# Expert groups of two 128-row halves, each with its own expert, in a fused cross-attention and mixture-of-experts kernel

## The chip, the cores and the metric

The kernel runs on one core of a Trainium2 chip. The metric is device time in microseconds (us), from the first to the last instruction of a launch with what lies around it. The kernel before took 2078.9 us (median of three runs, 2078.42 to 2081.09).

The core has five engines with an instruction stream each: TensorE (PE) multiplies matrices, VectorE (DVE), ScalarE (ACT) and GpSimd (POOL) work element by element, and SyncE (SP) issues transfers. Each stream has a sequencer in front of the engine. [...]

## The reference

The inputs are 32 sequences of 256 tokens with 256 features, and a context of the same shape. All is float32.

```python
# x, context: (32, 256, 256)
x = x + bidirectional_cross_attention(layernorm(x), context)   # 8 heads of 64, output projection and bias
h = layernorm(x).reshape(8192, 256)
probs = softmax(h @ gate_w.T)                   # 16 experts
topk_w, topk_idx = top_k(probs, 4)              # 4 experts per token, weights divided by their sum
for each token and each of its 4 experts e:
    act = silu(h @ w1[e]) * (h @ w3[e])         # 256 -> 128
    out += weight * (act @ w2[e])               # 128 -> 256
x = x + out
```

Every token goes to 4 of 16 experts, so 32768 rows have to pass through the expert weights. How many rows an expert gets is known only when the router has run.

## The kernel before, in words

Stage A (from the start to about 1490 us) loops over the 32 sequences: projections, attention, layer norms, router. For every token it writes four copies of its normalised row into the DRAM tensor `x_rows`, one into the region of each chosen expert (`send`, line 515, indirect transfers that POOL issues). `base` counts on the chip how full each region is.

Between the stages DVE makes a plan (lines 1013 to 1034): from the counts it works out how many groups each expert needs, and for each group number the expert and the first row. PE transposes the two lists into one row each, and DVE copies them into `table_row` (line 113), a table of two lists on one partition from which the engines later read single numbers into registers. Meanwhile SP and ACT write pad rows behind the last row of each expert's region (`pad_experts`, line 381), so that the last, partly filled group of an expert holds harmless rows that are sent to a dump area.

The expert stage (`stage_b`, line 356) works on groups of 256 rows of one expert. 32768 / 256 = 128 full groups and one more for each of 16 experts, to cover the partly filled ones, make 144; all 144 are worked on whatever the counts are. Eight groups stand unrolled at the start, then a loop of 16 iterations with 8 groups each, then eight unrolled at the end. Each group goes through a pipeline that is written out by hand:

- SP reads the group's first row from `table_row` into a register and loads 256 rows into one of eight buffers `xg` (`load_group`, line 447). It loads a buffer again only when the outputs of the group eight places earlier have been sent (`y_sent`).
- PE transposes the rows (`p_xt`, line 1368); ACT and DVE split the transposed rows into a high and a low part (`xgT_hi`, `xgT_lo`).
- PE multiplies them with gate and up weights (`p_gu`, line 1379): for each half `n` of 128 rows and each half `k` of the features three products (high by high, high by low, low by high), 12 matrix multiplications.
- ACT and DVE form `gated`; PE transposes it (`p_at`, line 1389), ACT and DVE split it, and PE multiplies with the down weights (`p_y`, line 1397), 6 multiplications. ACT copies the result out, POOL sends it to `y_rows` by an indirect transfer for each half.

The body `group(j, r)` of PE (line 1359) does, in this order: transposes of group j+1, `p_gu` of group j, `p_at` of group j-1, `p_y` of group j-2. The weights of all 16 experts lie in SBUF, and which expert's weights a multiplication reads is given by a register. `expert_of` (line 1354) fills it from `table_row` with an instruction that reads memory (TENSOR_LOAD in the trace) and register operations around it. For `p_y`, and for each half `k` of `p_gu`, further register operations turn the expert number into addresses. In the first two bodies of an iteration the expert of group j-2 is read a second time, since its register belonged to the iteration before. All this stands in PE's one instruction stream, between the matrix instructions.

After the stage SP loads `y_in`, and DVE forms the weighted sums (line 1073) until the end.

Of the kernel before, what the change touches and what calls it, by code (L numbers as in the profile page):

```python
# [33 lines left out]
def spread(ap, axis, shape):  # L34

    return ap.unsqueeze(axis).to_broadcast(shape)
# [9 lines left out]
def xattn_moe_kernel(nc, x, ctx, Wq1, Wk1, Wv1, Wq2, Wk2, Wv2, alpha_attn, Wout, bout,  # L46
# [13 lines left out]
    SCALE = HEAD_DIM ** -0.5  # L60
    TOKENS = B * S
    TT = TOKENS // P
    GROUP = 2 * P

    REGION = TOKENS + GROUP
    ROW = D + 4

    GROUPS = TOKENS * TOP_K // GROUP + E
    MOST = TOKENS // GROUP
    DUMP = TOKENS * TOP_K  # L70
    PIECE = KT * INNER
    LOADS = 8
    Z_AHEAD = 24
    TC = -(-GROUPS // P)
    assert B > E + 2 and S == 2 * P and D == 2 * P and INNER == 4 * P and I == P and B >= 4 and B % 4 == 0
    assert math.frexp(SCALE)[0] == 0.5
    assert GROUPS % LOADS == 0 and GROUPS >= 3 * LOADS
    ROUTER_STEPS = 20

    x_rows = nc.dram_tensor("x_rows", [E * REGION + E * GROUP, ROW], F32, kind="Internal").ap()  # L80
    y_rows = nc.dram_tensor("y_rows", [DUMP + 2 * E * GROUP, D], F32, kind="Internal").ap()
    mid_rows = nc.dram_tensor("mid_rows", [TOKENS, D], F32, kind="Internal").ap()
    pad_image = nc.dram_tensor("pad_image", [E * GROUP, ROW], F32, kind="Internal").ap()

    with ExitStack() as stack:
        def sb(name, shape, dt=F32, stack=stack):
# [33 lines left out]
        with ExitStack() as a:  # L120

            wp = [sb("wp_hi", [P, 6, KT, INNER], F32R, a), sb("wp_lo", [P, 6, KT, INNER], F32R, a)]
            qT = [[sb(f"qT{d}_{part}", [P, PAIRS, S], F32R, a) for part in ("hi", "lo")] for d in range(2)]
            kT = [[sb(f"kT{d}_{part}", [P, PAIRS, S], F32R, a) for part in ("hi", "lo")] for d in range(2)]
            val = [sb(f"val{d}", [P, ST, INNER], stack=a) for d in range(2)]
            rowsT = [[sb(f"rowsT{i}_{part}", [P, KT, S], F32R, a) for part in ("hi", "lo")] for i in range(2)]
            gate_rows = sb("gate_rows", [E, D], stack=a)
            rows = sb("rows", [P, ST, D], stack=a)

            x_in = sb("x_in", [P, ST, D], stack=a)
            x_res = sb("x_res", [P, ST, D], stack=a)
            x_mid = sb("x_mid", [P, ST, D], stack=a)
            probs = [sb(f"probs{i}", [P, 2, ST, S], stack=a) for i in range(2)]
            probsT = [sb(f"probsT{i}", [P, 2, ST, S], stack=a) for i in range(2)]
            attnT = sb("attnT", [P, PAIRS, S], stack=a)
            routed = sb("routed", [P, ST, TOP_K, ROW], stack=a)
            moeT = [sb("moeT_hi", [P, KT, S], F32R, a), sb("moeT_lo", [P, KT, S], F32R, a)]
            middle_slot = sb("middle_slot", [P, PIECE], stack=a)[:, :]
            pad_target = sb("pad_target", [P, 2 * E, 2, ROW - D], I32, a)  # L140
# [230 lines left out]

        def fill_pad(eng, to_rows, first, n):

            to = to_rows[first:first + GROUP, :].rearrange("(n p) d -> p n d", p=P)
            eng.dma_start(to[:, :, 0:D], spread(bias[:, :], 1, [P, 2, D])).then_inc(pads_filled, 16)
            eng.dma_start(to[:, :, D:ROW].bitcast(I32), pad_target[:, n, :, :],
                          allow_slow_non_contiguous=True).then_inc(pads_filled, 16)

        FILLED = 64 * E
# [1 line left out]
        def pad_experts(eng, experts):  # L381

            for e in experts:
                row = eng.value_load(base_i[0:1, e:e + 1], min_val=e * REGION, max_val=e * REGION + TOKENS)
                eng.dma_start(x_rows[bass.ds(row, GROUP), :],
                              pad_image[e * GROUP:(e + 1) * GROUP, :]).then_inc(pads_sent, 16)

        @block.sync
        def _(sp):  # L390
# [35 lines left out]
            sp.wait_ge(consts_set, 7)  # L426
            for e in range(E):
                iteration(1 + e, True, True)
                fill_pad(sp, x_rows, E * REGION + e * GROUP, E + e)
                fill_pad(sp, pad_image, e * GROUP, e)  # L430
# [14 lines left out]
            sp.wait_ge(table_set, 1)  # L445

            def load_group(j, r):
                row = sp.value_load(table_row[0:1, 0, bass.ds(j, 1)], min_val=0, max_val=E * REGION + (E - 1) * GROUP)
                sp.dma_start(xg[r][:, :, 0:D + 1],
                             x_rows[bass.ds(row, GROUP), 0:D + 1].rearrange("(n p) d -> p n d", p=P)).then_inc(xg_in[r], 16)  # L450

            for r in range(LOADS):
                load_group(r, r)
# [33 lines left out]
        def _(pool):  # L487
            for t in (ident, before, ones, routed):
# [8 lines left out]
            pool.iota(pad_target[:, :, :, :], [[GROUP, 2 * E], [P, 2], [0, ROW - D]], base=DUMP, channel_multiplier=1).then_inc(consts_set, 1)  # L497
            pool.memset(mhalf[:, :], -0.5).then_inc(consts_set, 1)
            for t, pattern, start, mult in (
                    (expert[:, :], [[1, E]], 0, 0),  # L500
                    (region[:, :], [[REGION, E]], 0, 0),
                    (base[:, :], [[REGION, E]], 0, 0),
                    (target[:, :, :], [[P * TOP_K, ST], [1, TOP_K]], 0, TOP_K),
                    (fills[:, :], [[GROUP, MOST]], 0, 0),
                    (tri[:, :, :], [[1, E], [-1, E]], 0, 0),
                    (group_no[:, :], [[P, TC]], 0, 1)):
                pool.iota(t, pattern, base=start, channel_multiplier=mult,
# [253 lines left out]
        def _(dve):  # L761
# [269 lines left out]
            planned(dve.scalar_tensor_tensor(table[:, 0, :], tstart[:, :], float(GROUP), trow[:, :], ALU.mult, ALU.add))  # L1031
            assert n_steps[0] == PLAN
            dve.wait_ge(table_t, 1)
            dve.tensor_copy(flat(table_row[:, :, :]), p_x[0:1, 0:2 * TC * P]).then_inc(table_set, 1)

            late_pieces(LATE_AHEAD, LATE)
# [41 lines left out]
        def _(pe):  # L1079
# [263 lines left out]
            stage_a(pe, iteration)  # L1343

            pe.wait_ge(plan_step, PLAN)
            for v in range(2):
                for c in range(TC):
                    mm = pe.transpose(p_x[0:1, (v * TC + c) * P:(v * TC + c + 1) * P], table[:, v, c:c + 1], ident[:, :])
            mm.then_inc(table_t, 1)
            pe.wait_ge(table_set, 1)  # L1350
            pe.wait_ge(middle_hi, MIDDLE)
            pe.wait_ge(late_lo, LATE)

            def expert_of(j):
                return pe.value_load(table_row[0:1, 1, bass.ds(j, 1)], min_val=0, max_val=E - 1)

            experts = {}

            def group(j, r):
# [10 lines left out]
                if exists(j):  # L1370
# [4 lines left out]
                    for n in range(2):  # L1375
                        m = 0
                        for k in range(KT):
                            for h, a in PASSES:
                                mm = pe.matmul(p_gu[:, i, n, :], xgT[i][h][:, n, k, :],  # L1379
                                               wgu[a][:, bass.ds(experts[r], 1), k, :, :].rearrange("p e g i -> p (e g i)"),  # L1380
                                               start=(m == 0), stop=(m == 5))
                                m += 1
                    mm.then_inc(gu_done, 1)
# [7 lines left out]
                if exists(j - 2):  # L1391
# [3 lines left out]
                    for n in range(2):  # L1395
                        for m, (h, a) in enumerate(PASSES):
                            mm = pe.matmul(p_y[:, i, n, :], actT[i][h][:, n, :],  # L1397
                                           wdn[a][:, bass.ds(experts[(r - 2) % LOADS], 1), :].rearrange("p e d -> p (e d)"),
                                           start=(m == 0), stop=(m == 2))
                    mm.then_inc(down_done, 1)  # L1400

            def xg_loads(j, r):

                return 16 // LOADS * (j - r % LOADS) + 16

            stage_b(pe, group, before=1, after=2)

# [24 lines left out]
```

## Time and profile before

| what | value |
|---|---|
| median of three runs | 2078.9 us |
| profiled execution, its own time | 2082.6 us |
| its span, first to last instruction | 2080.8 us |
| PE busy | 1866.5 us, 90% of the span |
| DVE busy | 1395.6 us, 67% |
| ACT busy | 1247.3 us, 60% |
| POOL busy | 1224.3 us, 59% |
| mean granted TensorE clock | 0.955 of full speed |

[...] Stage A fills the span to about 1490 us, the plan and the pads follow, the expert stage runs from about 1534 to 1958 us, and the weighted sums take the rest. A busy share of PE is not a measure of peak, since the multiplications overlap in the engine; the start times of successive ones show the pace.

### The profile page before, as it was taken

To read this page: it belongs to the slowest core of one execution; us is meant where nothing else is said; L and a number is where in the kernel's file an instruction comes from. 1 tells how busy PE (TensorE), PEld (TensorE's weight loads), DVE (VectorE), ACT (ScalarE), POOL (GpSimd) and SP (SyncE) were. 2 spreads that over 40 slices of the span, in tenths; PEclk is the share of its full clock that TensorE was granted. 3 is DMA by queue.
4 is the path that set the end of the run, shared out by engine and by line. 5 is a ranking of instruction groups with operands and counts; after the bars stand their busy time and mean duration, and the time that the engine had idled before them with its cause. 6 is when DMAs were issued, how large, how long until landed. Compare 5 with 4: busy or idle time off the path is not lost.

```text
span 2080.8 us, 52464 instructions
## 1 busy us (share of the span) xinstructions
PE 1866.5 (90%) x15782; PEld 1649.6 (79%) x15783; DVE 1395.6 (67%) x3205; ACT 1247.3 (60%) x3605; POOL 1224.3 (59%) x1683
## 2 busy tenths in 40 slices
PE   5899999999999999999999999999659999999600
PEld 4688888888888888888888888888449999999600
DVE  4376776666677666677776677766556666666598
ACT  3666667666667666666766666666425565556300
POOL 2266666666666667666666666667546666666500
PEclk9899999999999999999999999999869999999855
DMA  3312111112111111111111111111568666666599
GB/s 114 107 48 66 46 51 46 54 51 67 53 51 46 48 51 54 51 36 41 36 46 42 50 36 41 36 43 41 155 188 264 202 179 183 186 177 185 192 411 361
DMA packets 159062, 214.92 MB, mean 103 GB/s; under 512 B 24480, under 2 KB 131632, under 8 KB 158768
## 3 DMA queue, kind: packets, MB, share of 16 engines
q1 hardware_dynamic: 123952, 132.08, 21.2%
q0 software_dynamic: 26112, 71.86, 9.3%
q10 hardware_dynamic: 8960, 10.52, 1.5%
q8 instruction: 18, 0.29, 0.1%
q14 instruction: 20, 0.16, 0.0%
HBM read 117.28 MB, written 101.38 MB: 105 GB/s over the span
## 4 chain that ended last, share of the span: by engine, by line
PE 78%; DVE 7%; DMA 6%; POOL 3%; issue 3%; ACT 2%; SPq 0%; DVEq 0%; POOLq 0%; ACTq 0%
PE p_av L1199 11%; PE p_pt L1179 10%; PE p_gu L1379 10%; PE p_s L1162 10%; PE p_s L1103 9%; PE p_x L1103 5%; PE p_y L1397 4%; PE p_x L1232 4%; DVE z_ahead L1073 4%; PE p_s L1113 3%; DMA x_rows<-routed,slot_i 3%; PE p_xt L1368 3%; PE p_av L1103 2%; PE p_pt L1103 2%; POOL x_rows L518 1%
## 5 line engine op out<-in xcount | busy, mean ns | idle before, releaser
L526 POOL TENSOR_TENSOR probs<-probs,inv 128x256 f32<-128x256 f32 x1024 | 596.5, 613 | 378.8 <-DVE inv L885 378.1
L631 ACT ACTIVATE probs<-p_s,nmx 128x256 f32<-128x256 f32 x1024 | 473.1, 483 | 59.3 <-PE p_pt L1179 42.1
L878 DVE TENSOR_REDUCE nmx<-p_s 128x4 f32<-128x1024 f32 x256 | 312.1, 1219 | 142.4 <-PE p_s L1162 142.4
L573 POOL DMA_INDIRECT y_rows<-y_out,xg x288 | 276.2, 959 | 159.6 <-issue 102.9
L518 POOL DMA_INDIRECT x_rows<-routed,slot_i x256 | 262.3, 1024 | 148.9 <-DVE target L870 88.9
L1179 PE MATMUL p_pt<-ident,probs 128*128 128x128 f32 x2048 | 292.5, 279 | 6.6 <-POOL probs L526 4.1
L1199 PE MATMUL p_av<-probsT,val 128*64 128x256 f32 x2048 | 256.1, 390 | 8.7 <-DVE probsT L773 6.2
L1179 PEld LDWEIGHTS p_pt<-ident,probs 128*128 128x128 f32 x2048 | 229.9, 142 | 39.8 <-issue 9.2
L619 ACT COPY probsT<-p_pt 128x512 f32<-128x512 f32 x256 | 151.3, 591 | 166.6 <-PE p_pt L1179 166.6
L631 ACT ACTIVATION_READ_ACCUMULATOR probs<-p_s,nmx 128x1 f32 x1024 | 219.6, 214 | 0.0
L1199 PEld LDWEIGHTS p_av<-probsT,val 128*64 128x64 f32 x2048 | 135.8, 138 | 84.6 <-issue 23.8
L773 DVE COPY probsT<-p_pt 128x512 f32<-128x512 f32 x256 | 175.9, 687 | 37.3 <-PE p_pt L1179 34.6
L1379 PE MATMUL p_gu<-wgu_hi,xgT_hi 128*128 x576 | 175.5, 305 | 7.4 <-DVE gated L1047 6.0
L1162 PE MATMUL p_s<-kT_hi,qT_hi 64*128 64x256 f32 x1024 | 159.7, 308 | 7.7 <-ACT probs L631 6.3
L1379 PE MATMUL p_gu<-wgu_hi,xgT_lo 128*128 x576 | 163.2, 283 | 0.0
L1379 PE MATMUL p_gu<-wgu_lo,xgT_hi 128*128 x576 | 162.1, 281 | 0.0
L1103 PE MATMUL p_s<-rowsT_hi,wp_hi 128*128 128x256 f32 x512 | 152.2, 297 | 0.0
L1059 DVE TENSOR_TENSOR xgT_lo<-p_xt,xgT_hi 128x512 fp32r<-128x512 f32 x144 | 99.6, 692 | 73.5 <-ACT xgT_hi L749 73.5
L1162 PE MATMUL p_s<-kT_lo,qT_hi 64*128 64x256 f32 x1024 | 145.9, 282 | 0.0
L1162 PE MATMUL p_s<-kT_hi,qT_lo 64*128 64x256 f32 x1024 | 145.2, 280 | 0.0
L1103 PE MATMUL p_s<-rowsT_lo,wp_hi 128*128 128x256 f32 x512 | 144.5, 282 | 0.0
L1103 PE MATMUL p_s<-rowsT_hi,wp_lo 128*128 128x256 f32 x512 | 144.4, 282 | 0.0
(194 smaller groups left out, 4945.3 us busy)
## 6 DMA issues: line engine op xcount, KB each, us to landing
xg<-x_rows SPq DMA_DIRECT2D x144, 257.0 KB, 3.3
y_in<-y_rows SPq DMA_DIRECT2D x32, 1024.0 KB, 8.3
rows<-in_ctx_dram SPq DMA_DIRECT2D x32, 256.0 KB, 2.7
x_in<-in_x_dram SPq DMA_DIRECT2D x32, 256.0 KB, 2.8
mid_rows<-x_mid SPq DMA_DIRECT2D x32, 256.0 KB, 2.2
z_ahead<-mid_rows SPq DMA_DIRECT2D x24, 256.0 KB
out_dram<-z_ahead ACTq DMA_DIRECT2D x24, 256.0 KB, 8.4
y_rows<-y_out,xg POOLq DMA_INDIRECT x288
```

The lines of the kernel that those rows point to most:

```text
L518: pool.indirect_dma_start(x_rows, bass.IndirectOffsetOnAxis(ap=slot_i[:, t, k:k + 1], axis=0), routed[:, t, k, :], None).then_inc(rows_sen ...
L526: pool.tensor_tensor(pr[:, h, t, :], pr[:, h, t, :], rc[:, g:g + 1].to_broadcast([P, S]), ALU.mult).then_inc(normed_p, 1)
L573: pool.indirect_dma_start(y_rows, bass.IndirectOffsetOnAxis(ap=xg[r][:, i, D:D + 1].bitcast(I32), axis=0), y_out[r % 4][:, i, :], None).th ...
L619: act.copy(flat(probsT[u % 2][:, 0, :, :]), p_pt[:, 0, :]).then_inc(pt_out_a, 1)
L631: act.activation(probs[u % 2][:, h, t, :], p_s[:, 2 * (u % 2) + h, t * S:(t + 1) * S], ACT.Exp, bias=nmx[u % 2][:, g:g + 1], accum_out=sum ...
L773: dve.tensor_copy(flat(probsT[u % 2][:, 1, :, :]), p_pt[:, 1, :]).then_inc(pt_out_b, 1)
L878: dve.tensor_reduce(nmx[i][:, :], p_s[:, 2 * i:2 * i + 2, :].rearrange("p h (t k) -> p (h t) k", t=ST), AX.X, ALU.max, negate=True).then_i ...
L1103: mm = pe.matmul(proj_bank(n)[:, j * S:(j + 1) * S], wp[a][:, w, k, c:c + P], rowsT[w // 3][r][:, k, :], start=(i == 0), stop=(i == 5))
L1162: mm = pe.matmul(p_s[:, 2 * d + h, t * S:(t + 1) * S], qT[d][q][r:r + HEAD_DIM, p, t * P:(t + 1) * P], kT[d][k][r:r + HEAD_DIM, p, :], sta ...
L1179: mm = pe.transpose(p_pt[:, h, k * S + t * P:k * S + (t + 1) * P], probs[u % 2][:, h, t, k * P:(k + 1) * P], ident[:, :])
L1199: mm = pe.matmul(p_av[r:r + HEAD_DIM, 0:S], val[d][:, k, c:c + HEAD_DIM], probsT[u % 2][:, h, k, :], start=(d == 0 and k == 0), stop=(d == ...
L1379: mm = pe.matmul(p_gu[:, i, n, :], xgT[i][h][:, n, k, :], wgu[a][:, bass.ds(experts[r], 1), k, :, :].rearrange("p e g i -> p (e g i)"), st ...
```

## The change

A group is still 256 rows, but it is made of two halves of 128 rows, and each half has its own expert and its own first row. The plan is made in halves: 32768 / 128 + 16 = 272 halves, so 136 groups; the loop has 15 iterations in place of 16. Pads are 128 rows per expert in place of 256. SP reads two first rows and issues two loads of 128 rows per group. PE reads two experts per group, and each half's multiplications take the address of that half's expert. The two lists of the plan are three columns of 128 long in place of two, and are transposed into two PSUM banks and copied by two instructions.

```diff
-    GROUP = 2 * P
-    REGION = TOKENS + GROUP
+    HALF = P
+    REGION = TOKENS + HALF
...
-    GROUPS = TOKENS * TOP_K // GROUP + E
-    MOST = TOKENS // GROUP
+    HALVES = TOKENS * TOP_K // HALF + E
+    GROUPS = HALVES // 2
+    MOST = TOKENS // HALF
...
-    TC = -(-GROUPS // P)
+    TC = -(-HALVES // P)
...
         def pad_experts(eng, experts):
             for e in experts:
                 row = eng.value_load(base_i[0:1, e:e + 1], min_val=e * REGION, max_val=e * REGION + TOKENS)
-                eng.dma_start(x_rows[bass.ds(row, GROUP), :],
-                              pad_image[e * GROUP:(e + 1) * GROUP, :]).then_inc(pads_sent, 16)
+                eng.dma_start(x_rows[bass.ds(row, HALF), :],
+                              pad_image[e * HALF:(e + 1) * HALF, :]).then_inc(pads_sent, 16)
...
             def load_group(j, r):
-                row = sp.value_load(table_row[0:1, 0, bass.ds(j, 1)], min_val=0, max_val=E * REGION + (E - 1) * GROUP)
-                sp.dma_start(xg[r][:, :, 0:D + 1],
-                             x_rows[bass.ds(row, GROUP), 0:D + 1].rearrange("(n p) d -> p n d", p=P)).then_inc(xg_in[r], 16)
+                for n in range(2):
+                    row = sp.value_load(table_row[0:1, 0, bass.ds(2 * j + n, 1)], min_val=0,
+                                        max_val=E * REGION + (E - 1) * HALF)
+                    sp.dma_start(xg[r][:, n, 0:D + 1], x_rows[bass.ds(row, HALF), 0:D + 1]).then_inc(xg_in[r], 16)
...
-            dve.tensor_copy(flat(table_row[:, :, :]), p_x[0:1, 0:2 * TC * P]).then_inc(table_set, 1)
+            for v, bank in ((0, p_x), (1, p_av)):
+                dve.tensor_copy(table_row[:, v, :], bank[0:1, 0:TC * P]).then_inc(table_set, 1)
...
             def expert_of(j):
-                return pe.value_load(table_row[0:1, 1, bass.ds(j, 1)], min_val=0, max_val=E - 1)
+                return [pe.value_load(table_row[0:1, 1, bass.ds(2 * j + n, 1)], min_val=0, max_val=E - 1) for n in range(2)]
...
-                                               wgu[a][:, bass.ds(experts[r], 1), k, :, :].rearrange("p e g i -> p (e g i)"),
+                                               wgu[a][:, bass.ds(experts[r][n], 1), k, :, :].rearrange("p e g i -> p (e g i)"),
...
-                                           wdn[a][:, bass.ds(experts[(r - 2) % LOADS], 1), :].rearrange("p e d -> p (e d)"),
+                                           wdn[a][:, bass.ds(experts[(r - 2) % LOADS][n], 1), :].rearrange("p e d -> p (e d)"),
```

```order
L1368 MATMUL p_xt<-ident,xg 128x128 x3
L1355 ISA
L1355 TENSOR_LOAD table_row
L1355 ISA x2
L1373 REGISTER_ALU
L1379 ISA [waits act_set,xgT_lo_set]
L1379 MATMUL p_gu<-wgu_hi,xgT_hi 128x256
L1379 REGISTER_ALU
L1379 MATMUL p_gu<-wgu_lo,xgT_hi 128x256
L1379 MATMUL p_gu<-wgu_hi,xgT_lo 128x256
L1379 ISA
```

And the same place of the changed kernel:

```order
L1372 MATMUL p_xt<-ident,xg 128x128 x3
L1359 ISA
L1359 TENSOR_LOAD table_row
L1359 ISA x3
L1359 TENSOR_LOAD table_row
L1359 ISA x2
L1377 REGISTER_ALU
L1383 ISA [waits act_set,xgT_lo_set]
L1383 MATMUL p_gu<-wgu_hi,xgT_hi 128x256
L1383 REGISTER_ALU
L1383 MATMUL p_gu<-wgu_lo,xgT_hi 128x256
```

One reading of the table has become two, four register operations and memory reads more. After these rows the pair of an ISA and a REGISTER_ALU row stands twice per group at `p_gu` before (once for each half of the features), and four times in the changed kernel.

The second place is `p_y` in the same body, on PE. Before:

```order
L1397 ISA [waits y_set,actT_lo_set]
L1397 MATMUL p_y<-wdn_hi,actT_hi 128x256
L1397 REGISTER_ALU
L1397 MATMUL p_y<-wdn_lo,actT_hi 128x256
L1397 MATMUL p_y<-wdn_hi,actT_lo 128x256
L1397 MATMUL p_y<-wdn_hi,actT_hi 128x256
```

And in the changed kernel:

```order
L1401 ISA [waits y_set,actT_lo_set]
L1401 MATMUL p_y<-wdn_hi,actT_hi 128x256
L1401 REGISTER_ALU
L1401 MATMUL p_y<-wdn_lo,actT_hi 128x256
L1401 MATMUL p_y<-wdn_hi,actT_lo 128x256
L1401 ISA
L1401 MATMUL p_y<-wdn_hi,actT_hi 128x256
L1401 REGISTER_ALU
```

The second half of 128 rows has its own pair of register operations; before, it used the address of the first. The number of matrix multiplications in a body is the same. In the unrolled groups the single ISA row ahead of a TENSOR_LOAD and the REGISTER_ALU row at line 1373 (1377) are missing in both kernels, since the group's number is a constant there.

The third place is SP, which loads the rows of a group in the loop. Before:

```order
L24 REGISTER_ALU
L448 ISA [waits xg_t,y_sent2]
L448 TENSOR_LOAD table_row
L448 ISA x2
L449 ISA
L449 DMA xg<-x_rows 128x2x257
```

And in the changed kernel:

```order
L24 REGISTER_ALU
L451 ISA [waits xg_t,y_sent2]
L451 TENSOR_LOAD table_row
L451 ISA x2
L453 ISA
L453 DMA xg<-x_rows 128x257
L451 ISA
L451 TENSOR_LOAD table_row
L451 ISA x2
L453 ISA
L453 DMA xg<-x_rows 128x257
```

The wait stands once per group as before; the table is read twice and two transfers of half the size are issued.

## Rows read from the trace of the kernel before

**Rows 1.** The page: the chain that ended last, by engine.
```profile
PE 78%; DVE 7%; DMA 6%; POOL 3%; issue 3%; ACT 2%; SPq 0%; DVEq 0%; POOLq 0%; ACTq 0%
```
**Rows 2.** Busy time by engine, expert stage: us, busy (instructions), clock, DMA share, GB/s.
```profile
1560.00:1940.00 380.00, 372.35 (x3131) 364.69 (x3130) 243.79 (x523) 225.03 (x522) 249.96 (x261) 1.00 0.66 196
```
**Rows 3.** Instructions of lines 1368 and 1397: ns min/median/max, first and last start.
```profile
L1368 PE MATMUL p_xt<-ident,xg x576: 271/273/474, 1534.3 to 1950.3; 128*128 128x128 f32 x192
...
L1397 PE MATMUL p_y<-wdn_hi,actT_lo x288: 277/281/287, 1545.2 to 1957.8; 128*128 x144
```
**Rows 4.** Line 360, the loop's branch, on PE's sequencer; columns as in rows 3.
```profile
L360 PEldq FUSED_REGOPS  x16: 68/68/73, 1558.1 to 1908.4; - x16
...
L360 PEldq ALU_OP  x16: 32/32/32, 1582.5 to 1931.1; - x16
L360 PEldq COMPARE_BRANCH  x16: 76/208/221, 1582.6 to 1931.2; - x16
```
**Rows 5.** Timeline of PE: start us, duration; the first gate/up multiplication of two successive groups.
```profile
1704.65 0.37 PE L1379 MATMUL p_gu<-wgu_hi,xgT_hi 128*128 x1
...
1707.44 0.36 PE L1379 MATMUL p_gu<-wgu_hi,xgT_hi 128*128 x1
```
**Rows 6.** PE's sequencer from 1703.55 to 1705.60 us, by line; last row: from 1705.60.
```profile
L1355 PEldq FUSED_REGOPS  x2: 46/98/151, 1703.6 to 1704.1; - x2
L1355 PEldq TENSOR_LOAD <-table_row x1: 302/302/302, 1703.7 to 1703.7; - x1
L1355 PEldq SEQ_ASSERT  x1: 18/18/18, 1704.3 to 1704.3; - x1
...
L1373 PEldq ALU_OP  x1: 32/32/32, 1704.3 to 1704.3; - x1
...
L1379 PEldq FUSED_REGOPS  x2: 46/46/46, 1704.5 to 1704.8; - x2
L1379 PEldq ALU_OP  x2: 32/32/32, 1704.7 to 1704.9; - x2
...
L1397 PEldq FUSED_REGOPS  x1: 46/46/46, 1705.3 to 1705.3; - x1
L1397 PEldq ALU_OP  x1: 32/32/32, 1705.4 to 1705.4; - x1
...
L43 PEldq EVENT_SEMAPHORE  x4: 51/51/51, 1704.4 to 1705.5; - x4
...
L1355 PEldq FUSED_REGOPS  x2: 46/98/151, 1705.6 to 1706.1; - x2
```
**Rows 7.** Waits of PE's weight loads, 1600 to 1940 us: total, times, longest.
```profile
PEld p_gu L1379 <- issue: 10.4, 20, 1.1
```
**Rows 8.** Line 1355, the table readings of the whole stage; columns as in rows 3.
```profile
L1355 PEldq TENSOR_LOAD <-table_row x180: 295/306/836, 1535.8 to 1956.3; - x180
```
**Rows 9.** Timelines of POOL, PE, SP and DVE before the stage; last: busy times as in rows 2.
```profile
1516.53 7.91 POOL L518 DMA_INDIRECT x_rows<-routed,slot_i  x1 [0.30 <-issue]
...
1534.33 1.09 PE L1368 MATMUL p_xt<-ident,xg 128*128 128x128 f32 x4 [18.33 <-DMA xg<-x_rows]
...
1531.51 8.37 SPq L449 DMA_DIRECT2D xg<-x_rows  x8
...
1510.66 0.69 DVE L1017 TENSOR_TENSOR over<-count,fills 128x512 f32<-128x512 f32 x1
...
1518.00:1520.00 2.00, 0.00 (x0) 0.00 (x0) 2.00 (x2) 0.00 (x0) 2.00 (x1) 0.50 1.05 385
```
**Rows 10.** Waits of SP, 1558 to 1931 us; columns as in rows 7.
```profile
SPq L448 <- DMA y_rows<-y_out,xg: 181.6, 105, 3.7
```
**Rows 11.** Timeline of PE, busy times from 1470.6 us, and the chain's first expert group.
```profile
1469.52 0.28 PE L1243 MATMUL p_pt<-wgate,moeT_hi 128*128 128x32 f32 x1 [1.38 <-DVE moeT_lo L976]
...
1470.60:1473.90 3.30, 3.30 (x16) 1.63 (x16) 0.75 (x4) 1.93 (x8) 2.33 (x4) 0.50 1.02 292
...
1536.91 2.92 PE p_gu L1379 x12
```

More of the change, by code:

```diff
@@ L73, in xattn_moe_kernel @@
     Z_AHEAD = 24
-    TC = -(-GROUPS // P)
+    TC = -(-HALVES // P)
     assert B > E + 2 and S == 2 * P and D == 2 * P and INNER == 4 * P and I == P and B >= 4 and B % 4 == 0
     assert math.frexp(SCALE)[0] == 0.5
-    assert GROUPS % LOADS == 0 and GROUPS >= 3 * LOADS
+    assert HALVES % 2 == 0 and GROUPS % LOADS == 0 and GROUPS >= 3 * LOADS
     ROUTER_STEPS = 20
-    x_rows = nc.dram_tensor("x_rows", [E * REGION + E * GROUP, ROW], F32, kind="Internal").ap()
-    y_rows = nc.dram_tensor("y_rows", [DUMP + 2 * E * GROUP, D], F32, kind="Internal").ap()
+    x_rows = nc.dram_tensor("x_rows", [E * REGION + E * HALF, ROW], F32, kind="Internal").ap()
+    y_rows = nc.dram_tensor("y_rows", [DUMP + 2 * E * HALF, D], F32, kind="Internal").ap()
     mid_rows = nc.dram_tensor("mid_rows", [TOKENS, D], F32, kind="Internal").ap()
-    pad_image = nc.dram_tensor("pad_image", [E * GROUP, ROW], F32, kind="Internal").ap()
+    pad_image = nc.dram_tensor("pad_image", [E * HALF, ROW], F32, kind="Internal").ap()
     with ExitStack() as stack:
@@ L139, in xattn_moe_kernel @@
             middle_slot = sb("middle_slot", [P, PIECE], stack=a)[:, :]
-            pad_target = sb("pad_target", [P, 2 * E, 2, ROW - D], I32, a)
+            pad_target = sb("pad_target", [P, 2 * E, ROW - D], I32, a)
             small = lambda name, shape, dt=F32: sb(name, shape, dt, a)
@@ L372, in fill_pad @@
         def fill_pad(eng, to_rows, first, n):
-            to = to_rows[first:first + GROUP, :].rearrange("(n p) d -> p n d", p=P)
-            eng.dma_start(to[:, :, 0:D], spread(bias[:, :], 1, [P, 2, D])).then_inc(pads_filled, 16)
-            eng.dma_start(to[:, :, D:ROW].bitcast(I32), pad_target[:, n, :, :],
+            to = to_rows[first:first + HALF, :]
+            eng.dma_start(to[:, 0:D], bias[:, :]).then_inc(pads_filled, 16)
+            eng.dma_start(to[:, D:ROW].bitcast(I32), pad_target[:, n, :],
                           allow_slow_non_contiguous=True).then_inc(pads_filled, 16)
@@ L428, in _ @@
                 iteration(1 + e, True, True)
-                fill_pad(sp, x_rows, E * REGION + e * GROUP, E + e)
-                fill_pad(sp, pad_image, e * GROUP, e)
+                fill_pad(sp, x_rows, E * REGION + e * HALF, E + e)
+                fill_pad(sp, pad_image, e * HALF, e)
             with sp.Fori(1 + E, B - 1) as b:
@@ L444, in _ @@
             sp.wait_ge(pads_sent, 16 * E)
-            sp.wait_ge(table_set, 1)
+            sp.wait_ge(table_set, 2)
             def load_group(j, r):
-                row = sp.value_load(table_row[0:1, 0, bass.ds(j, 1)], min_val=0, max_val=E * REGION + (E - 1) * GROUP)
-                sp.dma_start(xg[r][:, :, 0:D + 1],
-                             x_rows[bass.ds(row, GROUP), 0:D + 1].rearrange("(n p) d -> p n d", p=P)).then_inc(xg_in[r], 16)
+                for n in range(2):
+                    row = sp.value_load(table_row[0:1, 0, bass.ds(2 * j + n, 1)], min_val=0,
+                                        max_val=E * REGION + (E - 1) * HALF)
+                    sp.dma_start(xg[r][:, n, 0:D + 1], x_rows[bass.ds(row, HALF), 0:D + 1]).then_inc(xg_in[r], 16)
             for r in range(LOADS):
@@ L496, in _ @@
                                base=0, pattern=[[1, P]], channel_multiplier=-1).then_inc(consts_set, 1)
-            pool.iota(pad_target[:, :, :, :], [[GROUP, 2 * E], [P, 2], [0, ROW - D]], base=DUMP, channel_multiplier=1).then_inc(consts_set, 1)
+            pool.iota(pad_target[:, :, :], [[HALF, 2 * E], [0, ROW - D]], base=DUMP, channel_multiplier=1).then_inc(consts_set, 1)
             pool.memset(mhalf[:, :], -0.5).then_inc(consts_set, 1)
@@ L503, in _ @@
                     (target[:, :, :], [[P * TOP_K, ST], [1, TOP_K]], 0, TOP_K),
-                    (fills[:, :], [[GROUP, MOST]], 0, 0),
+                    (fills[:, :], [[HALF, MOST]], 0, 0),
                     (tri[:, :, :], [[1, E], [-1, E]], 0, 0),
@@ L1030, in _ @@
             dve.tensor_scalar(table[:, 1, :], texp[:, :], float(E - 1), None, ALU.min)
-            planned(dve.scalar_tensor_tensor(table[:, 0, :], tstart[:, :], float(GROUP), trow[:, :], ALU.mult, ALU.add))
+            planned(dve.scalar_tensor_tensor(table[:, 0, :], tstart[:, :], float(HALF), trow[:, :], ALU.mult, ALU.add))
             assert n_steps[0] == PLAN
             dve.wait_ge(table_t, 1)
-            dve.tensor_copy(flat(table_row[:, :, :]), p_x[0:1, 0:2 * TC * P]).then_inc(table_set, 1)
+            for v, bank in ((0, p_x), (1, p_av)):
+                dve.tensor_copy(table_row[:, v, :], bank[0:1, 0:TC * P]).then_inc(table_set, 1)
             late_pieces(LATE_AHEAD, LATE)
@@ L1345, in _ @@
             pe.wait_ge(plan_step, PLAN)
-            for v in range(2):
+            for v, bank in ((0, p_x), (1, p_av)):
                 for c in range(TC):
-                    mm = pe.transpose(p_x[0:1, (v * TC + c) * P:(v * TC + c + 1) * P], table[:, v, c:c + 1], ident[:, :])
+                    mm = pe.transpose(bank[0:1, c * P:(c + 1) * P], table[:, v, c:c + 1], ident[:, :])
             mm.then_inc(table_t, 1)
-            pe.wait_ge(table_set, 1)
+            pe.wait_ge(table_set, 2)
             pe.wait_ge(middle_hi, MIDDLE)
@@ L1402, in xg_loads @@
             def xg_loads(j, r):
-                return 16 // LOADS * (j - r % LOADS) + 16
+                return 32 // LOADS * (j - r % LOADS) + 32
             stage_b(pe, group, before=1, after=2)
```

## The prediction

> **What bounds the kernel now.** I began with the page's chain of the work that ended last: PE holds 78% of it [rows 1]. Whatever spares PE work can pay, and whatever makes PE wait costs in full. The change touches the expert stage, so I next read where that stage begins and ends. The first transposes `p_xt` start at 1534.3 us, the last `p_y` multiplication at 1957.8 [rows 3]: 423.5 us for 144 groups. [...] The stage is bound by PE. The timeline gives its pace where nothing disturbs it: the first `p_gu` of two successive groups at 1704.65 and 1707.44, so 2.79 us for the matrix work of one group [rows 5]. The loop's branches, 16 of them from 1582.6 to 1931.2 [rows 4], give 348.6 / 15 = 23.24 us per iteration of eight groups, or 2.905 per group; 8 x 2.79 = 22.3, so 0.9 us per iteration is lost.
>
> The last thing to read is what the profile does not count as busy: the register work in PE's own stream. Between 1703.55 and 1705.60 the sequencer does exactly the 15 operations of one group's body, and the next body begins at 1705.6 [rows 6]. There it had just fallen behind at the start of an iteration and was catching up, so this is its pace when it waits for nothing: 2.05 us per body. The 15 durations sum to 46 + 302 + 151 + 18 (table reading) + 32 + 2 x 78 (`p_gu`) + 78 (`p_y`) + 4 x 51 (waits) = 987 ns. The other 1063 ns lie between the operations, 71 ns for each. Matrix instructions that are handed on between them lengthen it little: the same 71 ns covers them. So the sequencer needs 2.05 us per group where PE needs 2.79, and the difference hides it. At the start of an iteration, with a branch and two more table readings, the cover is thin: PE's weight loads wait there on "issue" 20 times in 340 us, up to 1.1 us [rows 7].
>
> **The change part by part.** Matrix work per group is unchanged, and 8 of 144 groups go. At the present pace that is worth 8 x 2.905 = 23.2 us.
>
> Against it stands the register work, which grows in every body. A second table reading adds 517 ns of durations in four operations: 517 + 4 x 71 = 0.80 us. Three more address pairs (two at `p_gu`, one at `p_y`) add 3 x (78 + 2 x 71) = 0.66 us [rows 6]. Together 1.46, so the body becomes 2.05 + 1.46 = 3.51 us. That is more than the 2.79 of the matrix work: the cover is gone, and PE's stream becomes bound by its sequencer. PE can't do the rest of its queue meanwhile, since the next multiplications stand behind the register work in the same stream. No other engine is late at that pace: POOL, the busiest, has 250 us of 380 at 2.9 us per group.
>
> From below, the added work costs nothing if the 71 ns between operations shrink when more of them follow one another; that is a rival below. From above, a table reading took up to 836 ns, with a median of 306 [rows 8]. If every second one took 836, the body would grow by 0.53 us, 72 us over 136 groups. I take 302, because the long ones can stand behind a full queue of matrix work, and in the changed kernel that queue runs empty.
>
> [...] By shown durations alone the added work would be 517 + 3 x 78 = 0.75 us, the body 2.80, and the sum that of the rival that hides it.
>
> An iteration of the loop: 8 x 3.51 = 28.1; the two bodies that read the experts of an earlier group again now read 2 x 2 numbers, 4 x 0.80 = 3.2; the branch with 32 + 208 + 68 ns [rows 4] and three gaps is 0.5. Sum 31.8 us. Fifteen iterations take 477, where the loop before took 1931.3 - 1558.1 = 373.2 [rows 4]. That is +104.
>
> The unrolled groups lack one operation of 46 ns ahead of each table reading and one of 32: a body is 3.51 - 2 x 0.117 - 0.103 = 3.17 us. At the end, eight bodies and four repeated readings (0.68 each) make 28.1, and I add 4.2 for the two trailing bodies; before, the stretch from 1931.3 to 1957.8 took 26.5. That is +6. At the head, SP issued eight loads in 8.4 us [rows 9], 1.1 for each, so the second group's two loads end 2.2 us after the first's; then eight bodies follow, two of them lighter. I take 28 us for 23.8 before: +4.
>
> The start of the stage gains. Its first transposes waited 18.33 us for the rows [rows 9], and these waited for POOL's last sends. One send took 7.91 us, in a stretch where the DMA engines were full (share 1.05) [rows 9]: 16 pad transfers of 256 rows each went at the same time. With half the bytes the stall can shrink to about 1 us or stay as it is; against it stands the second load of the first group, 1.1 us. The bounds are -7 and +1; I take -5, since the full stretch is most of the cause. The plan's work on 64 columns in place of 32 doubles an operation of 0.69 us [rows 9] and the reduction after it, 1.4 us, beside the sends, which end later; if the sends ended first, it would cost that 1.4.
>
> SP issues two loads per group, about 2.3 us with its waits beyond that; it waited 182 of 373 us in the loop [rows 10], so it keeps up with 3.5 us per group. Stage A and the weighted sums keep their instructions; halved pads and one more transpose cost nothing that PE's chain sees.
>
> Sum: +104 + 6 + 4 - 5 = +109. The profiled execution took 2082.6 us, so 2191.6; it lies 3.7 above the median of the runs, so the forecast is 2188 us.
>
> **The rivals.** *The register work stays hidden (not slower).* Price and place: the loop bodies. It decides at 2.79 - 2.05 = 0.74 us of added work per body; below that PE stays at 2.79, and only the gains are left: 2082.6 - 23.2 - 5 - 3.7 = 2051 us. For it: bodies in the middle of an iteration run at 2.79 as if the register work were free, and shown durations alone add just 0.75. Against it: the catching-up body repeats every 2.05 us though PE's next work was at hand.
>
> [...]
>
> [...]
>
> **How the numbers follow.** Sequencer-bound: 0.74, with 2165 to 2210 as its own range. Falling clock at iteration starts: 0.10, 2213. Half clock: 0.03, 2409. Hidden: 0.08, 2051. Partly hidden, a body between 2.8 and 3.5 us: 0.05, around 2120. The forecast is 2188. The range 2150 to 2225 takes in the forecast's unknowns (start -7 to +1, longer table readings on some 30 of the 72 us) and the second case, and leaves out hidden, half clock and most of the partly hidden. Less than 0.2% (4 us) can't be told from no change. Faster is the hidden case, 0.08; same 0.02, between the cases; slower 0.90.
>
> **What would show it.** Branches of the loop 31.8 us apart, 15 of them; successive `p_gu` 3.5 us apart in mid-iteration; PE idle about 0.7 us before each group's `p_gu` with "issue" as releaser, and PE's busy share in the stage near 80%; bodies of PE's sequencer back to back without waiting; first `p_xt` near 1529 and last `p_y` near 2066 us. It is wrong if groups follow at 2.8 us, if the idle time ends on DMA `xg` (SP or the loads late), or if the granted clock in the stage is below 1.00 for long.

## The result, and the profile after

The changed kernel took 2203.6 us (median of four runs, 2202.3 to 2207.2), the kernel before beside it 2078.7: a ratio of 1.061 [1.0595, 1.0621]. It is slower by 125 us; the forecast was 2188 us, 16 us too low and inside its range. The profiled execution took 2207.2 us, with a span of 2205.4.

The page's chain of the work that ended last has twice the share of "issue" that it had before (3%, [rows 1]):

```profile
PE 81%; issue 6%; DVE 5%; DMA 4%; POOL 2%; ACT 1%; SPq 1%; POOLq 0%; DVEq 0%; ACTq 0%
```

"issue" is time in which the engine waited for nothing that the profile shows. The next fence has the expert stage by engine (columns as in [rows 2]): its loop, then a piece of 4 us and the 24 us behind it.

```profile
1560.00:2040.00 480.00, 379.21 (x2808) 350.50 (x2806) 217.21 (x466) 203.97 (x467) 222.78 (x233) 0.95 0.47 139
1791.70:1795.70 4.00, 3.75 (x18) 3.76 (x19) 0.89 (x3) 0.76 (x2) 0.61 (x1) 0.57 0.46 128
1795.70:1820.00 24.30, 20.08 (x160) 18.46 (x159) 12.54 (x27) 11.40 (x26) 11.96 (x13) 1.00 0.44 129
```

PE was busy for 98% of the stage [rows 2]; now it is 79%, and no other engine has taken its place: DVE, ACT and POOL all have less than half. The mean clock is 0.95, since it falls to 0.50 for some 3.4 us at the start of most iterations (12 of 14, once for 6.8 us); in between it is 1.00. What PE waits for, in the same 480 us (total, times, longest):

```profile
PEld p_gu L1383 <- issue: 105.1, 109, 1.5
PE p_gu L1383 <- DVE gated L1051: 49.4, 78, 0.9
...
PE p_gu L1383 <- issue: 31.6, 31, 1.3
PEld p_xt L1372 <- issue: 24.3, 19, 1.7
```

Nearly every group (109 of some 117) waits at `p_gu` on "issue", where 20 did before [rows 7]. The row that names DVE's `gated` misleads. PE's sequencer did not wait for it. The next fence has two successive groups from PE's timeline, and the one after it all register work between them, by line (columns as in [rows 6]). PEldq stands for PE's sequencer there; between the two groups its rows are table readings of 298 and 307 ns, other register operations of 18 to 151 ns and four semaphore waits of 51 ns:

```profile
1808.16 0.38 PE L1383 MATMUL p_gu<-wgu_hi,xgT_hi 128*128 x1 [0.81 <-DVE gated L1051]
...
1811.71 0.38 PE L1383 MATMUL p_gu<-wgu_hi,xgT_hi 128*128 x1 [0.50 <-DVE gated L1051]
```

```profile
L1359 PEldq FUSED_REGOPS  x4: 46/106/151, 1809.9 to 1811.1; - x4
L1359 PEldq TENSOR_LOAD <-table_row x2: 298/302/307, 1810.0 to 1810.8; - x2
L1359 PEldq SEQ_ASSERT  x2: 18/18/18, 1810.6 to 1811.3; - x2
...
L1383 PEldq ALU_OP  x4: 32/32/32, 1808.2 to 1808.9; - x4
L1383 PEldq FUSED_REGOPS  x4: 46/46/46, 1808.3 to 1811.6; - x4
...
L1401 PEldq FUSED_REGOPS  x2: 46/46/46, 1809.3 to 1809.5; - x2
L1401 PEldq ALU_OP  x2: 32/32/32, 1809.4 to 1809.6; - x2
...
L1377 PEldq ALU_OP  x1: 32/32/32, 1811.4 to 1811.4; - x1
...
L43 PEldq EVENT_SEMAPHORE  x4: 51/51/51, 1809.0 to 1811.5; - x4
```

That is 25 operations where there were 15. Their durations sum to 1.75 us; the 3.55 us from group to group leave 1.80 / 25 = 72 ns for the space between two of them, the 71 ns of [rows 6]. The sequencer waited at none of the four semaphores. A wait's own row has 51 ns in every case, in both kernels; the space behind it was up to 1.91 us in the loop of the kernel before, and here it is 0.14 us at most. Over the whole loop, taking the records of the trace one after the other, the excess behind waits, counted above 71 ns, is 1.8 us of 494; before, it was 63.7 us of 373.

The account of the span by the loop's branches and the stage's ends:

```profile
L362 PEldq FUSED_REGOPS  x15: 78/78/88, 1555.7 to 2017.2; - x15
...
L362 PEldq COMPARE_BRANCH  x15: 76/207/227, 1590.4 to 2049.7; - x15
```

```profile
L1372 PE MATMUL p_xt<-ident,xg x544: 270/272/476, 1527.5 to 2073.5; 128*128 128x128 f32 x182
```

```profile
L1401 PE MATMUL p_y<-wdn_hi,actT_lo x272: 276/283/415, 1539.4 to 2083.4; 128*128 x136
```

| stretch | before, us | after, us | difference | forecast |
|---|---|---|---|---|
| start to first `p_xt` | 1534.3 | 1527.5 | -6.8 | -5 |
| head, to the loop | 23.8 | 28.2 | +4.4 | +4 |
| loop | 373.2 | 494.1 | +120.9 | +104 |
| tail, to the last `p_y` | 26.5 | 33.6 | +7.1 | +6 |
| behind the stage | 123.0 | 122.0 | -1.0 | 0 |

An iteration takes (2049.7 - 1590.4) / 14 = 32.8 us; 31.8 were forecast.

### The profile page after: what moved, and what is told of

It reads as the page before. It is cut to its first block, busy times and chain, and to the rows that moved or that the text cites. A ratio compares the mean times of both kernels' runs of the same rounds, so it can differ in the third digit from the quotient of the medians.

```text
span 2205.4 us, 54117 instructions
## 1 busy us (share of the span) xinstructions
PE 1888.5 (86%) x15592; PEld 1647.7 (75%) x15593; DVE 1380.4 (63%) x3174; ACT 1237.3 (56%) x3573; POOL 1208.9 (55%) x1667
## 4 chain that ended last, share of the span: by engine, by line
PE 81%; issue 6%; DVE 5%; DMA 4%; POOL 2%; ACT 1%; SPq 1%; POOLq 0%; DVEq 0%; ACTq 0%
PE p_gu L1383 11%; PE p_pt L1183 11%; PE p_av L1203 10%; PE p_s L1166 9%; PE p_s L1107 8%; PE p_x L1236 5%; PE p_y L1401 5%; PE p_x L1107 4%; PE p_s L1117 3%; DVE z_ahead L1077 3%; PE p_xt L1372 3%; PE p_av L1107 2%; PE p_pt L1107 2%; PE p_av L1117 2%; PE p_pt L1117 2%
## 5 line engine op out<-in xcount | busy, mean ns | idle before, releaser
L576 POOL DMA_INDIRECT y_rows<-y_out,xg x272 | 260.8, 959 | 305.7 <-ACT y_out L747 256.8
L1383 PEld LDWEIGHTS p_gu<-wgu_hi,xgT_hi 128*128 128x128 f32 x544 | 108.2, 199 | 117.8 <-issue 117.8
L737 ACT ACTIVATE gated<-p_gu 128x256 f32<-128x256 f32 x136 | 52.2, 384 | 243.6 <-PE p_gu L1383 243.6
L1048 DVE SCALAR_TENSOR_TENSOR gated<-gated,p_gu 128x256 f32<-128x256 f32 x136 | 57.3, 421 | 202.2 <-ACT gated L737 202.2
L1063 DVE TENSOR_TENSOR xgT_lo<-p_xt,xgT_hi 128x512 fp32r<-128x512 f32 x136 | 94.0, 691 | 101.7 <-ACT xgT_hi L752 101.7
```

The lines of the kernel that those rows point to most:

```text
L576: pool.indirect_dma_start(y_rows, bass.IndirectOffsetOnAxis(ap=xg[r][:, i, D:D + 1].bitcast(I32), axis=0), y_out[r % 4][:, i, :], None).th ...
L1383: mm = pe.matmul(p_gu[:, i, n, :], xgT[i][h][:, n, k, :], wgu[a][:, bass.ds(experts[r][n], 1), k, :, :].rearrange("p e g i -> p (e g i)"), ...
```

## The experiments

All ratios are to the kernel before, timed on the same chip. "Iteration" is the distance of the loop's branches, worked out as above; the changed kernel has 32.8 us, the kernel before 23.24.

**One expert for both halves.**

```diff
-    return [pe.value_load(table_row[0:1, 1, bass.ds(2 * j + n, 1)], ...) for n in range(2)]
+    return [pe.value_load(table_row[0:1, 1, bass.ds(2 * j, 1)], ...)] * 2
```

> The changed kernel, but PE reads one expert per group and both halves use it (the second half's own expert is left out, so its rows pass through the first half's weights). SP still issues two loads of 128 rows per group. Theory (PE's register work bounds the stage): one table reading and three address pairs less per body, 2.05 us of register work under 2.79 us of matrix work; loop iterations fall from 32.9 to about 23.2 us, the unrolled groups by some 10 us in all: 2203.6 - 15 x 9.7 - 10 = about 2048 us, PE busy again over 95% of the loop. Rival (the two loads per group or SP hold the stage): stays above 2180.

Measured: 2056.5 us, 0.991 [0.9894, 0.9928]. Its loop, and then its stage by engine:

```profile
L362 PEldq COMPARE_BRANCH  x15: 76/207/209, 1577.9 to 1908.8; - x15
```

```profile
1560.00:1900.00 340.00, 329.22 (x2750) 320.88 (x2749) 213.94 (x459) 197.76 (x460) 219.28 (x229) 1.00 0.65 193
```

An iteration takes (1908.8 - 1577.9) / 14 = 23.6 us, and PE is busy for 97% again. The 136 groups, the two loads of SP, the smaller pads and the longer plan were all still there. So the whole loss is in PE's register work, and without it the rest of the change gains 18 us. That is 8 us less than expected, of which 15 x 0.4 us are the iterations (23.2 were expected); why they are longer than those of the kernel before is not shown.

**The kernel before, with two readings and an address for each half.**

```diff
-    return pe.value_load(table_row[0:1, 1, bass.ds(j, 1)], ...)
+    return [pe.value_load(table_row[0:1, 1, bass.ds(j, 1)], ...) for n in range(2)]
...
-    wgu[a][:, bass.ds(experts[r], 1), k, :, :]
+    wgu[a][:, bass.ds(experts[r][n], 1), k, :, :]
```

> The kernel before (144 groups of one expert, one load each), but PE reads the group's expert number twice and gives each half the addresses of its own reading. Nothing else changes. Theory (register work): bodies become as long as in the changed kernel; 16 iterations at 32.9 in place of 23.24 us, and about 10 us in the unrolled groups: 2079 + 155 + 10 = about 2243 us. Rival (loads, halves or pads): 2079 us, as before.

Measured: 2222.1 us, 1.071 [1.0693, 1.0729]. The register work alone, with groups, loads, plan and pads of the kernel before, makes it at least as slow as the whole change does (1.061). It came 21 us under the expectation. I had taken the iteration of the changed kernel; here both readings have the same index, which saves eleven operations per iteration (209 in its records, 220 in those of the changed kernel), and it took (2064.2 - 1588.5) / 15 = 31.7 us:

```profile
L360 PEldq COMPARE_BRANCH  x16: 76/208/227, 1588.5 to 2064.2; - x16
```

Both halves read the same expert's weights here, so it is not the second expert's weights that cost the time.

**Two readings, the second number unused.**

```diff
+    both = [pe.value_load(table_row[0:1, 1, bass.ds(2 * j + n, 1)], ...) for n in range(2)]
+    return [both[0]] * 2
```

> The changed kernel with both table readings in place, but the second number is not used: both halves take the addresses of the first (the second half's own expert is left out). It takes away the three address pairs alone. Theory: 24 pairs per iteration at 0.24 us each, 5.7 us: iterations of about 27.2 us, just above the matrix work; 2203.6 - 15 x 5.7 - 9 = about 2109 us. If the readings alone were the cost, no change: 2204; if the pairs alone were, 2050.

Measured: 2117.0 us, 1.020 [1.0187, 1.0221]. Its loop:

```profile
L362 PEldq COMPARE_BRANCH  x15: 76/207/223, 1579.4 to 1962.5; - x15
```

(1962.5 - 1579.4) / 14 = 27.4 us. The three address pairs are worth 32.8 - 27.4 = 5.4 us per iteration, 0.68 per body; the prediction had 0.66. The time is 8 us above the 2109 expected.

**No bounds check at run time behind PE's readings.**

```diff
-    pe.value_load(table_row[...], min_val=0, max_val=E - 1)
+    nc.values_load_multi_w_load_instructions(table_row[...], engines=[PE], min_val=0, max_val=E - 1,
+                                             skip_runtime_bounds_check_because=...)[1][0]
```

> The changed kernel without the run-time bounds check behind each table reading on PE (DVE holds every entry of the table to 0..15 already). That takes two register operations per reading away, FUSED_REGOPS of 151 ns and SEQ_ASSERT of 18 ns, which with their gaps last 0.285 us. Theory: 20 readings per iteration, 5.7 us less: iterations of about 27.2 us; 2203.6 - 15 x 5.7 - 9 = about 2109 us. By shown durations alone 0.17 us per reading, 3.4 us per iteration: 2147. Rival (loads or SP): 2204.

Measured: 2113.9 us, 1.018 [1.0165, 1.0199]. Its loop:

```profile
L362 PEldq COMPARE_BRANCH  x15: 76/208/225, 1579.9 to 1962.8; - x15
```

27.35 us per iteration: 5.4 us for 20 checks, 0.27 each, of which only 151 + 18 ns are shown. The shown durations alone gave 2147 us, 33 too much; with the space between the operations it came within 5.

**The change again, the change with filling work for TensorE, and the change with pads prepared as before.** The first is the unedited kernel, for comparison on one chip. The second adds 16 multiplications into a `p_gu` buffer, which the group's own then overwrite, in bodies 0 and 1 of each iteration:

```diff
+    def fill(n):
+        if r < 2 and not isinstance(j, int):
+            for _ in range(n):
+                pe.matmul(p_gu[:, r % 2, 0, :], wgu_hi[:, 0, 0, 0, :], wgu_hi[:, 0, 0, :, :]..., start=True, stop=True)
...
+    fill(8)          # ahead of the transposes, and again ahead of expert_of(j)
```

The third prepares 256 pad rows per expert in stage A, as the kernel before does, and still writes 128 behind each region:

```diff
-    to = to_rows[first:first + HALF, :]
-    eng.dma_start(to[:, 0:D], bias[:, :])...
+    to = to_rows[first:first + 2 * HALF, :].rearrange("(n p) d -> p n d", p=P)
+    eng.dma_start(to[:, :, 0:D], spread(bias[:, :], 1, [P, 2, D]))...
```

> The changed kernel once more, unedited, as the measure for the next two kernels on the same chip: 1.060 to 1.062 of the kernel before, loop iterations of 32.9 us.

> The changed kernel with 16 more multiplications in each of the first two bodies of an iteration, ahead of the table readings, where PE is idle. They need no register work, write a PSUM tile that is overwritten after them, and keep PE busy there. Theory (PE's register work sets the time and the half clock at the start of an iteration costs nothing): the granted clock in the loop rises from 0.95 towards 1.00, and the time stays within 4 us of the changed kernel. Rival (each stretch at half clock costs up to 1.65 us): with the clock up the time falls by 10 to 25 us.

> The changed kernel, but the pad rows that SP prepares in the first 16 iterations of stage A are written 256 per expert as before (the second 128 are never used). The transfers behind the last rows stay at 128 rows. Theory (the 6.8 us by which the expert stage began earlier come from smaller preparing transfers in stage A): stage A's iterations of that part go from 44.7 back to 45.1 us, the stage begins 6 us later, the time rises by about 6 us. Rival (the smaller transfers before the stage gave it, or it is chance): no change.

Measured: unedited 2206.6 us, 1.059 [1.0574, 1.0604]; with filling work 2215.3, 1.063 [1.0616, 1.0647]; with the larger preparation 2216.8, 1.064 [1.0624, 1.0654].

The filling work kept the clock up through the whole loop (columns as above):

```profile
1560.00:2040.00 480.00, 410.76 (x3237) 382.36 (x3236) 215.22 (x461) 201.59 (x461) 220.48 (x230) 1.00 0.48 138
```

Its iterations come from the branches:

```profile
L362 PEldq COMPARE_BRANCH  x15: 76/208/221, 1591.2 to 2056.6; - x15
```

With the clock at 1.00 in place of 0.95 the iteration took 33.2 us, not less than 32.8. The rival, 10 to 25 us less, is out. My theory's "within 4 us" is missed too: with the filling work the kernel is 8.7 us slower. Since it has a price of its own, the experiment alone can't put a figure on the clock's. The changed kernel's own trace can: the clock fell in 12 of the 14 iterations between its branches, and in two it stayed at 1.00. These two, and then one with a fall of twice the length:

```profile
1656.70:1689.80 33.10, 24.80 (x195) 22.60 (x193) 14.93 (x32) 13.96 (x32) 15.36 (x17) 1.00 0.43 127
1820.70:1853.50 32.80, 24.83 (x196) 22.62 (x194) 14.93 (x32) 13.97 (x32) 15.34 (x17) 1.00 0.44 128
1689.80:1722.60 32.80, 27.12 (x195) 25.32 (x193) 14.93 (x32) 14.07 (x32) 15.27 (x16) 0.90 0.44 128
```

The fall makes PE busy for 2.3 us more, and the iteration is no longer for it; the 12 with a fall average 32.8 us.

The larger preparation costs 10.2 us, where 6 were expected. Stage A's loop on PE has 29 iterations; SP prepares pad rows in its iterations 1 to 16, which go with the first 15 of these. The branches of PE's sequencer there, first the unedited kernel's, then this one's:

```profile
L350 PEldq COMPARE_BRANCH  x29: 76/208/231, 175.7 to 1430.4; - x29
```

```profile
L350 PEldq COMPARE_BRANCH  x29: 76/208/238, 175.8 to 1437.0; - x29
```

1261.2 against 1254.7: 6.5 us of it lie in stage A. By the records the first 14 distances average 45.5 us against 45.0; the later ones are 44.6 in both. The first `p_xt` starts 8.2 us later. The two profiled executions differ by 7.5 us in all (2217.1 and 2209.5); the profiled one of the unedited kernel was the longest of its five, so the 10.2 us of the medians need no further cause.

**One reading of two numbers, without a check.**

```diff
+    return nc.values_load_multi_w_load_instructions(table_row[0:1, 1, bass.ds(2 * j, 2)], engines=[PE],
+        min_val=0, max_val=E - 1, skip_runtime_bounds_check_because=...)[1]
```

> The changed kernel, but PE reads both experts of a group with one table reading of two numbers, and without the run-time bounds check. Theory: a body loses 2 x 0.285 us of checks and about 0.46 us for the second reading, 3.65 - 1.03 = 2.6 us of register work, less than the 2.79 of the matrix work, which bounds the loop again: iterations of about 23.4 us, time about 0.99 of the kernel before. If the address pairs (which stay) were what counts, it would stay above 2100 us.

Measured: 2081.1 us, 0.998 [0.9975, 0.9995]: the loss is gone, the gain has not come. The reading of two numbers takes much longer than that of one (302):

```profile
L1359 PEldq TENSOR_LOAD <-table_row x170: 531/549/1046, 1530.5 to 1953.8; - x170
```

Its branches:

```profile
L362 PEldq COMPARE_BRANCH  x15: 76/208/212, 1580.3 to 1927.9; - x15
```

The iteration takes 24.8 us, where 23.4 were expected. Inner bodies run at PE's 2.8 to 2.9 us; bodies 0 and 1, which read twice, take 3.65 us each and the last one 3.3 (mean distances of the transposes).

**The same without the repeated readings**, and **the kernel before with the same economy.** The numbers stay in fixed registers, so bodies 0 and 1 need not read the last two groups' again. The edit in the changed kernel; in the kernel before it is the same with one number:

```diff
+    held = [[pe.alloc_register(f"expert{r}_{n}") for n in range(2)] for r in range(LOADS)]
+    def expert_of(j, r):
+        pe.reg_load(held[r], table_row[0:1, 1, bass.ds(2 * j, 2)])
...
-    if exists(j - 2) and r < 2:
-        experts[(r - 2) % LOADS] = expert_of(j - 2)
```

> The changed kernel with one table reading of both expert numbers into fixed registers, no run-time bounds check behind it, and no second reading of the last two groups' numbers in bodies 0 and 1 (the fixed registers still hold them). Theory: PE's sequencer is the whole cost of the change. With one reading in every body the trace showed inner bodies already at PE's own 2.80 us and only bodies 0 and 1, which read twice, at 3.8 and 4.1 us; one iteration took 24.8 us. Without the repeated readings these two lose 0.6 us and more each: iterations of 22.5 to 23.5 us, over 17 iterations 22 to 38 us less than the 2081 us before it, so 2043 to 2060 us, ratio 0.980 to 0.989 to the kernel before. Rival: the long bodies 0 and 1 come from the loop's branch and the fall of TensorE's clock there, not from the readings: 2075 to 2082 us, ratio 0.996 to 1.00.

> The kernel before with the same cheap way of naming experts: fixed registers, one number per group, no run-time bounds check, no repeated readings; 144 groups of one expert as they were. It tells what the economy of registers gives without the change, and so what the 136 groups are worth by themselves. Theory: the kernel before waits for PE's own work in the inner bodies (2.79 us each), so only bodies 0 and 1 can gain: iterations from 23.2 to 22.4 to 23.0 us, 18 iterations: 4 to 15 us, 2063 to 2075 us, ratio 0.993 to 0.998; the changed kernel with the same registers then lies one iteration (22 us) and the smaller pads (some 6 us) below, less what its second pair of addresses leaves. Rival: the readings cost the kernel before as much as the changed one: 2040 us, ratio 0.98, and the 136 groups are worth nothing by themselves.

Measured: the changed kernel 2065.0 us, 0.992 [0.9904, 0.9931]; the kernel before 2072.6, 0.996 [0.9944, 0.9973]. The first is the fastest version in which each half has its own expert: 18 us below the kernel before. It is 5 us above its expected range; the repeated readings were worth some 14 us (by the ratios), not 22 to 38. Its loop, and then its stage by engine:

```profile
L362 PEldq COMPARE_BRANCH  x15: 76/207/217, 1579.4 to 1910.2; - x15
```

```profile
1560.00:1900.00 340.00, 329.34 (x2741) 319.94 (x2741) 213.40 (x457) 197.06 (x457) 218.25 (x229) 1.00 0.66 192
```

(1910.2 - 1579.4) / 14 = 23.6 us, PE busy for 97%. The kernel before with the same economy has 22.6 us, eight times 2.82:

```profile
L360 PEldq COMPARE_BRANCH  x16: 76/208/217, 1582.4 to 1921.0; - x16
```

So the 136 groups and the smaller pads together are worth 7.5 us, not the iteration of 22 us and the 6 us for the pads that I expected between the two. Most of it is the earlier start. The first `p_xt`, without and then with the change:

```profile
L1370 PE MATMUL p_xt<-ident,xg x576: 270/272/476, 1536.1 to 1940.0; 128*128 128x128 f32 x192
```

```profile
L1376 PE MATMUL p_xt<-ident,xg x544: 270/272/473, 1527.6 to 1929.3; 128*128 128x128 f32 x182
```

From there to the last `p_y` the stage takes 411.6 us without and 409.3 us with the change. One iteration less saves 22.6 us; 15 iterations that are each 1.06 us longer give 16 back, and the unrolled groups at the head 4. The iterations lose it in body 0 (3.4 us from its transposes to the next) and in single bodies of 3.5 to 4.6 us. Long readings go with these: of the ten distances over 3.45 us between the first `p_gu` of two groups, nine hold a reading of over 720 ns. Little is left to cover one. An iteration has 156 register operations and waits of 11.45 us in all, by the records; at 72 ns of space each they make 22.7 us, beside 8 x 2.79 = 22.3 of matrix work. What makes a reading long is not settled:

```profile
L1361 PEldq TENSOR_LOAD <-table_row x136: 532/540/1025, 1529.9 to 1930.7; - x136
```

## Why the prediction was right, point by point

**The step that decided it holds.** PE's stream went over from its matrix work to its sequencer. The forecast body of 3.51 us stood as 3.55 between the two groups shown (3.5 to 3.7 us on average by place in mid-iteration), with 25 operations, as forecast, and 72 ns for the 71. Taking away either part of the register work gives the time back: the address pairs 0.68 us per body (0.66 in the sum), a check 0.27 us, and all of it together the whole loss and more. Adding it to the kernel before makes the loss without any of the rest. The durations that the profile shows are less than half of it, 1.75 us of 3.55 (987 ns of 2.05 us before); the rest is the space between the operations.

**What was mis-sized: the loop, +120.9 for +104.** The term is the table reading, taken at 302 ns because the long ones were thought to stand behind a full queue of matrix work, which would run empty. They did not go away. In the whole stage:

```profile
L1359 PEldq TENSOR_LOAD <-table_row x340: 293/302/730, 1529.7 to 2081.8; - x170
```

The median is what I took, but over the records of the 14 iterations the mean is 340 ns, and 65 of 280 are over 330. Twenty readings per iteration make 20 x 38 = 0.76 us of the 1.0 us that an iteration was longer; the rest is spread over other operations. The prediction named this as an open bound and put 30 of 72 us of it into the range. What makes a reading long is not settled. The mean of the kernel before would not have been exact either: it is 390 ns over its loop, and with 20 x 88 ns more the iteration would have been forecast at 33.6 us.

**The start, -6.8 for -5, came from another cause.** The forecast let POOL's stalled send shrink with the pads. It did not:

```profile
1511.42 8.09 POOL L521 DMA_INDIRECT x_rows<-routed,slot_i  x1 [0.30 <-issue]
```

8.09 us, against 7.91 [rows 9]. The gain is in stage A, which the prediction left at nothing: the first 14 distances of its branches are some 0.4 us shorter with half the pad rows to prepare, and preparing 256 rows again takes that back. Across the twelve traces their mean is 45.2 to 45.5 us in the four kernels that prepare 256 rows and 44.8 to 45.0 in the eight that prepare 128. A single start tells less: the first `p_xt` comes at 1529.1 to 1537.9 us in the four and at 1524.4 to 1530.0 in the eight. So this term was wrong in its place, and that its size came near is luck. It offsets 1.8 us of the 16.9 by which the loop was mis-sized.

**The rivals.** "Hidden" fails by the 32.8 us. The fall of the clock at the iteration's start, which had a chance of 0.10, did happen: it was 0.50 for 3.4 us in 12 of 14 iterations. It cost nothing that shows: iterations with and without it take 32.8 and 32.8 to 33.1 us, and the slower PE only used up its idle time (27.1 us busy for 24.8 in the iteration with the longest fall). Its time of 2213 us is the forecast with 15 x 1.65 = 25 us more, half of a stretch of 3.3 us at 0.50 [rows 11] in each iteration; no run shows this term as lost time. The half clock through the stage (0.03) did not come. Its 2409 us takes 2 x 2.79 = 5.58 us for each body, the author's estimate, which no run shows either: the clock was 0.50 and 1.00 in one iteration, 0.95 in the mean, and a body took 3.55 us.

**What was said to show** did: back-to-back sequencer, "issue" at nearly every group, PE's share at 79% (80% was forecast), the end of the stage 17 us late by the loop's own excess. One sign was read too simply: for 78 groups the profile names DVE's `gated`, not "issue", although the space behind the sequencer's waits, 0.14 us at most, shows that it reached them when they were already met.

## What to carry to other kernels

Add up an engine's register work per body, with the space between operations, and compare it with the engine's own work before adding any: here 2.05 us hid under 2.79 for nothing, and 3.5 cost 0.8 us in every group. A finer choice of weights by register paid here only when its readings were few (no run-time check, no repeated reading, numbers held in registers), and then 18 us, of which 10 come from the same economy without the change. A mean from a distribution with a long tail, not its median, belongs into a sum over hundreds of operations, with a range, since the tail changed from kernel to kernel (means of 390 and 340 ns).

## What was not expected of the hardware

- A reading of two neighbouring numbers takes 549 ns, one 302: the second costs 247 ns, nearly a reading of its own, and saves only the operations around it.
- Single readings of up to 730 ns came though PE idled for a fifth of the time (busy for 79% of the loop).
- POOL's stalled send took 7.91 us with pads of 256 rows and 8.09 with 128: half the bytes, the same stall.
- The granted clock fell to half for some 3.4 us in 12 of 14 iterations (once for 6.8), and these took 32.8 us on average, the two in which it stayed at 1.00 took 33.1 and 32.8.
